# A recommender's interaction and top layers: new blocks for the on-chip tables, another order of the last two tiles, and the interaction product cut into pieces

### What does this kernel compute?

```python
e = stack([tbl_f[ids[:, f]] for f in range(26)], axis=1)          # 2048 x 26 x 128
all_emb = concatenate([r_bottom_output[:, None, :], e], axis=1)   # 27 features
gram = einsum('bfd,bgd->bfg', all_emb, all_emb)
z = gram[:, triu_i, triu_j]                                       # 351 pairs
h = concatenate([z, r_bottom_output], axis=1)                     # 479 columns
h = maximum(h @ W_top1 + b_top1, 0)                               # 512
h = maximum(h @ W_top2 + b_top2, 0)                               # 256
y = h @ W_top3                                                    # 2048 x 1
```

### What does the change do?

It has four parts. The hot tables' blocks begin at other tiles (46 picks and not 40), and tiles 14 and 15 take no hot rows by gather any more (264 gathers of one table and not 280). The tables are loaded and split in another order, and a table is first picked at its first block. The steps of the last two tiles have an order of their own: hidden2 of tiles 10 and 11 stands in tile 14's window, the layers of tiles 12 and 13 and of tile 14 stand around and behind the last interaction product, and the last two tiles share one buffer of bottom rows and pairs. Each half of an interaction product is given out in eight pieces of eight products, and after each piece (for the last tile after every second) TensorE does one step of a pick (two products) or of a layer (one product).

```diff
 HP = 125
-EVEN_A, EVEN_B = [0, 3, 7, 11], [0, 2, 5, 9, 13]
-ODD_A, ODD_B = [2, 4, 8, 12], [2, 6, 10]
 HOT = [9, 2, 21, 4, 22, 7, 8, 24, 12, 13]
-STARTS = [ODD_A, ODD_A, ODD_B, ODD_B, EVEN_A, EVEN_A, EVEN_A, [0, 2, 6, 10], EVEN_B, EVEN_B]
+STARTS = [[2, 4, 8, 12], [2, 5, 9, 13], [2, 6, 10, 14], [2, 3, 7, 11, 15], [0, 1, 5, 9, 13], [0, 3, 7, 11, 15],
+          [0, 3, 7, 11, 15], [0, 2, 6, 10, 14], [0, 1, 5, 9, 13], [0, 4, 8, 12]]
 NHOT = len(HOT)
 CUT = [TABLE_ROWS[t] // HP for t in HOT]
 COLD = [t for t in range(TABLES) if t not in HOT]
@@ -32,13 +31,13 @@
 RING = 4
 
 
-EXTRA = {0: 1, 1: 1, 14: 2, 15: 2}
+EXTRA = {0: 1, 1: 1}
 GATHERS = [(t, g) for t in range(NT) for g in range(NGROUP + EXTRA.get(t, 0))]
 ROWS_RING = 10
 
 
-LOADED = [5, 6, 8, 4, 7, 9, 0, 1, 2, 3]
-RAW_AT = ["E0", "E1", "E2", "W2", "H1", "GR", "W2", "W1", "H1", "W1"]
+LOADED = [4, 8, 7, 5, 6, 9, 0, 3, 2, 1]
+RAW_AT = ["E0", "E1", "E2", "W1", "GR", "HT", "W2", "W1", "H1", "W1"]
 
 
 def blocks():
@@ -55,15 +54,17 @@
 
 FIRST = [(n, s, tiles) for n, s, tiles in blocks() if s == 0]
 FIRST.sort(key=lambda b: LOADED.index(b[0]))
-LATER = sorted([b for b in blocks() if b[1] > 0], key=lambda b: b[1])
+LATER = sorted([b for b in blocks() if b[1] > 0], key=lambda b: (b[1], LOADED.index(b[0])))
...
+def part(c):
+
+    at = P if c == LAST else 0
+    return (c - 1 if c == LAST else c) % 2, slice(at, at + P * len(CHUNKS[c]))
...
         def tower_steps(t):
 
             steps = []
-            for c, tiles in enumerate(CHUNKS):
-                if len(tiles) == 2 and t == tiles[-1] + 1:
+            for c, tiles in enumerate(CHUNKS[:LAST - 2]):
+                if t == tiles[-1] + 1:
                     steps += [("hidden1", c, 0)]
-                if len(tiles) == 2 and t == tiles[-1] + 2:
-                    steps += [("hidden1", c, 1), ("hidden2", c, 0), ("y", c, 0)]
-                if len(tiles) == 1 and t == tiles[0] + 1:
-                    steps += [("hidden1", c, 0), ("hidden1", c, 1), ("hidden2", c, 0), ("y", c, 0)]
+                if t == tiles[-1] + 2:
+                    steps += [("hidden1", c, 1)] + ([("hidden2", c, 0), ("y", c, 0)] if c < LAST - 3 else [])
             return steps
 
+        def turns(t):
+            return [("turn", t, g) for g in range(NGROUP + EXTRA.get(t, 0))]
+
+        def picks_from(t):
+            return [("pick", p, 0) for p in range(NPICK) if PICKS[p][1] == t]
+
+
+        BESIDE = {}
+
+        def beside(gram, other, parts=1):
+
+            BESIDE[gram] = (other, parts)
+            return gram
+
         def window(t):
 
-            picks = [("pick", p, 0) for p in range(NPICK) if PICKS[p][1] == t + 1]
+            picks, tower = picks_from(t + 1), tower_steps(t)
+            late = [x for x in tower if x[0] == "y"]
+            tower = [x for x in tower if x[0] != "y"]
             steps = []
-            tower = tower_steps(t)
-            if t % 2 == 0:
-                steps = picks + tower
-            else:
-                while picks or tower:
-                    steps += picks[:1] + tower[:1]
-                    picks, tower = picks[1:], tower[1:]
-            turns = [("turn", t, g) for g in range(NGROUP + EXTRA.get(t, 0))]
-            if t >= NT - 2:
-                mixed = []
-                while turns:
-                    few = 2 if steps[1:] and steps[1][0] == "y" else 1
-                    mixed += turns[:1] + (steps[:few] if len(turns) > 1 else [])
-                    turns, steps = turns[1:], steps[few:] if len(turns) > 1 else steps
-                return mixed + steps + [("gram", t, 0), ("gram", t, 1)]
-            late = [x for x in steps if x[0] == "y"]
-            steps = [x for x in steps if x[0] != "y"]
-            middle = steps[-1:]
-            steps = steps[:-1]
+            while picks or tower:
+                steps += picks[:1] + tower[:1]
+                picks, tower = picks[1:], tower[1:]
+            steps, (first, second) = steps[:-2], steps[-2:]
             mixed = []
-            while len(turns) > 2:
-                mixed += turns[:1] + steps[:1]
-                turns, steps = turns[1:], steps[1:]
-            return mixed + turns + steps + [("gram", t, 0)] + middle + [("gram", t, 1)] + late
-
-        def prologue():
-
+            for x in turns(t):
+                mixed += [x] + steps[:1]
+                steps = steps[1:]
+            return mixed + steps + [beside(("gram", t, 0), first), first, beside(("gram", t, 1), second), second] + late
+
+        def first_window():
+
+            picks, rows = picks_from(0), turns(0)
             steps = []
-            turns = [("turn", 0, g) for g in range(NGROUP + EXTRA.get(0, 0))]
-            for p in range(len(FIRST)):
-                steps.append(("pick", p, 0))
-                if p % 2 == 1:
-                    steps += turns[:1]
-                    turns = turns[1:]
-            return steps + turns + [("gram", 0, 0), ("gram", 0, 1)]
-
-        STEPS = prologue() + [x for t in range(1, NT) for x in window(t)] + tower_steps(NT)
+            for k, x in enumerate(picks):
+                steps += [x] + (rows[k // 2:k // 2 + 1] if k % 2 == 1 else [])
+            first, second = picks_from(1)
+            return (steps + rows[len(picks) // 2:]
+                    + [beside(("gram", 0, 0), first), first, beside(("gram", 0, 1), second), second])
+
+        def last_windows():
+
+            c = LAST - 3
+            rows, picks = turns(NT - 2), picks_from(NT - 1)
+            a, b = ("gram", NT - 2, 0), ("gram", NT - 2, 1)
+            steps = [rows[0], picks[0], rows[1], picks[1]] + rows[2:] + picks[3:]
+            steps += [beside(a, picks[2]), picks[2], beside(b, ("hidden2", c, 0)), ("hidden2", c, 0), ("y", c, 0)]
+            rows = turns(NT - 1)
+            a, b = ("gram", NT - 1, 0), ("gram", NT - 1, 1)
+            x = ("hidden1", c + 1, 1)
+            steps += rows[:1] + [("hidden1", c + 1, 0)] + rows[1:] + [beside(a, x, 2), beside(b, x, 2), x]
+            steps += [("hidden2", c + 1, 0), ("hidden1", c + 2, 0), ("y", c + 1, 0), ("hidden1", c + 2, 1),
+                      ("hidden2", c + 2, 0), ("y", c + 2, 0)]
+            return steps + [("hidden1", LAST, 0), ("hidden1", LAST, 1), ("hidden2", LAST, 0), ("y", LAST, 0)]
+
+        STEPS = first_window() + [x for t in range(1, NT - 2) for x in window(t)] + last_windows()
...
-                eng.dma_start(zT[0:K, kt, 0:Q * n], src[:, 0:SHIFTS, :]).then_inc(z_in, 16)
+                eng.dma_start(zT[0:K, kt, part(c)[1]], src[:, 0:SHIFTS, :]).then_inc(z_in[c % 2], 16)
...
             def load_bottom(c):
-                n = P * len(CHUNKS[c])
                 at = P * CHUNKS[c][0]
-                sp.dma_start(botT[:, c % 2, 0:n], bottom[:, at:at + n]).then_inc(bottom_in[c % 2], 16)
+                sp.dma_start(botT[:, c % 2, :], bottom[:, at:at + CN]).then_inc(bottom_in[c % 2], 16)
...
                 if c > 0:
-                    sp.wait_ge(work_full, WORK[("hidden1", c - 1, 1)] + 1)
+                    sp.wait_ge(work_full, WORK[("hidden1", c - 2 if shared else c - 1, 1)] + 1)
...
-                if kind == "gram" and y == 1 and x + 1 < NT:
-                    stage(x + 1)
+                for t in range(NT - 1):
+                    if step == BESIDE[("gram", t, 1)][0]:
+                        stage(t + 1)
...
-                        last.then_inc(onehot_used, 1)
-                last.then_inc(feat_full, 1)
+                        if c == CUT[n] - 1:
+                            last.then_inc(feat_full, 1)
+                        elif c == hi - 1:
+                            last.then_inc(onehot_used, 1)
+                        yield
+                if p + 2 < NPICK:
+                    spread_ids(p + 2)
 
...
                         b = G * q + (G // 2) * u + m
                         last = nc.tensor.matmul(workP[32 * q:32 * q + 32, work_at(step), m * NF:(m + 1) * NF],
                                                 embT[:, b, :], embT[:, b, 0:NF], start=True, stop=True)
+                    if m == G // 2 - 1:
+                        last.then_inc(work_full, 1)
+                    if m % 2 == 1:
+                        yield
+
+            def hidden1(c, y):
+
+                step = ("hidden1", c, y)
+                n = len(CHUNKS[c]) * P
+                half, cols = part(c)
+                wait_work_free(step)
+                if y == 0:
+                    pe.wait_ge(weights_in, 16 * 5)
+                    pe.wait_ge(bottom_in[half], 16 * ((c - (c == LAST)) // 2 + 1))
+                for k in range(2):
+                    col = slice((2 * y + k) * P, (2 * y + k + 1) * P)
+                    acc = workP[:, work_at(step), k * CN:k * CN + n]
+                    nc.tensor.matmul(acc, w1_sb[:, 3, col], botT[:, half, cols], start=True, stop=False)
+                    yield
+                    if y == k == 0:
+                        pe.wait_ge(z_in[c % 2], 16 * 3 * (c // 2 + 1))
```

(118 more changed lines are left out.)

### Where does the old version spend its time?

One profiled execution on the slowest core, in us unless ns is written; L12 is line 12 of the kernel. 1 busy time (PEld: TensorE's weight loads), 2 busy tenths in 40 slices (PEclk: granted clock), 3 DMA queues, 4 the chain that ended last, 5 costly groups with the idle time before them and its releaser, 6 DMA issues.

```text
span 409.5 us, 12612 instructions
## 1 busy us (share of the span) xinstructions
PE 346.1 (85%) x5732; PEld 296.1 (72%) x5732; DVE 215.4 (53%) x171; ACT 130.9 (32%) x233; POOL 267.5 (65%) x288
## 2 busy tenths in 40 slices
PE   0877879999999999999999899999999924788426
PEld 0876867888888788787888688988887723577325
DVE  5898499896656466794668257753540110011001
ACT  3667431151424251423323341424152310304100
POOL 6777777777777777777777777777777777400000
PEclk9989899999999999999999999999999985989658
DMA  7966345163125312352216221441262253130030
GB/s 200 240 159 137 100 123 159 56 132 94 53 67 128 97 55 66 72 147 58 69 54 145 75 70 54 105 117 55 72 132 91 59 128 95 42 65 0 5 57 1
DMA packets 44996, 37.21 MB, mean 91 GB/s; under 512 B 33467, under 2 KB 38661, under 8 KB 44943
## 3 DMA queue, kind: packets, MB, share of 16 engines
q1 hardware_dynamic: 34308, 17.78, 19.0%
q0 software_dynamic: 8960, 18.37, 16.2%
q10 hardware_dynamic: 1675, 0.26, 0.4%
HBM read 30.19 MB, written 6.20 MB: 89 GB/s over the span
## 4 chain that ended last, share of the span: by engine, by line
PE 74%; DVE 8%; DMA 7%; issue 6%; SPq 2%; ACT 2%; ACTq 0%; DVEq 0%
PE featP L570 15%; PE featP L571 15%; PE workP L600 13%; PE workP L621 12%; PE workP L628 7%; PE featP L583 6%; DVE onehot L415 5%; PE workP L617 4%; DMA scratch<-gram 3%; DMA zT<-scratch 2%; DVE hot_lo L430 2%; PE idsP L543 2%; DMA embT<-table 1%; SPq L260 1%; SPq L269 1%
## 5 line engine op out<-in xcount | busy, mean ns | idle before, releaser
L344 POOL DMA_INDIRECT rows<-table,idx_all x280 | 266.6, 952 | 86.5 <-issue 82.3
L415 DVE TENSOR_TENSOR onehot<-idsP,rowid 125x1536 fp32r<-125x1536 f32 (+4 forms) x105 | 177.7, 1743 | 21.0 <-PE featP L571 19.8
L570 PE MATMUL featP<-onehot,hot_hi 125*128 125x512 f32 (+2 forms) x370 | 136.0, 374 | 12.6 <-DVE hot_lo L430 6.6
L571 PE MATMUL featP<-onehot,hot_lo 125*128 125x512 f32 (+2 forms) x370 | 132.2, 364 | 0.0
L570 PEld LDWEIGHTS featP<-onehot,hot_hi 125*128 125x128 f32 x370 | 71.7, 194 | 23.6 <-DVE hot_lo L430 7.1
L571 PEld LDWEIGHTS featP<-onehot,hot_lo 125*128 125x128 f32 x370 | 71.8, 194 | 7.4
L621 PE MATMUL workP<-zT,w_sb 126*128 126x256 f32 (+1 forms) x216 | 53.5, 389 | 21.8 <-DMA zT<-scratch 21.8
L600 PE MATMUL workP<-embT 128*32 128x27 f32 x4096 | 56.2, 198 | 17.9 <-issue 12.6
L600 PEld LDWEIGHTS workP<-embT 128*32 128x32 f32 x4096 | 47.1, 113 | 31.3 <-issue 29.1
L621 PEld LDWEIGHTS workP<-zT,w_sb 126*128 126x128 f32 x216 | 42.1, 214 | 28.5 <-DMA zT<-scratch 23.2
L350 DVE COPY gram<-workP 128x432 f32<-128x432 f32 x16 | 9.7, 607 | 98.1 <-PE workP L600 93.2
(11 more groups left out here) (31 smaller groups left out, 95.9 us busy)
## 6 DMA issues: line engine op xcount, KB each, us to landing
scratch<-gram SPq DMA_DIRECT2D x28, 189.0 KB
rows<-table,idx_all POOLq DMA_INDIRECT x280
zT<-scratch SPq DMA_DIRECT2D x21, 126.0 KB
embT<-table SPq DMA_DIRECT2D x3, 560.0 KB
w_sb<-table SPq DMA_DIRECT2D x2, 560.0 KB
w_sb<-w SPq DMA_DIRECT2D x1, 1024.0 KB
w_sb<-table SPq DMA_DIRECT2D x2, 448.0 KB
h1T<-table SPq DMA_DIRECT2D x2, 448.0 KB
```

The lines of the kernel that those rows point to most:

```text
L344: nc.gpsimd.indirect_dma_start(rows[:, slot, m, :], None, tables[(COLD + HOT)[GROUP * g + m]], bass.IndirectOffsetOnAxis(ap=idx_all[:, k, ...
L415: nc.vector.tensor_tensor(onehot[:, j % 3, 0:hi - lo, 0:cols], idsP[0:HP, p % 2, 0:cols].unsqueeze(1).to_broadcast([HP, hi - lo, cols]), r ...
L570: nc.tensor.matmul(acc, hot_hi[n][:, c, :], columns, start=c == 0, stop=False)
L571: last = nc.tensor.matmul(acc, hot_lo[n][:, c, :], columns, start=False, stop=c == CUT[n] - 1)
```

### How fast was the old version?

| what | us |
|---|---|
| time before, median of 3 runs | 413.83 (412.84 to 415.11) |
| the profiled execution's own time | 411.35 |
| its span in the profile | 409.5 |
| PE (TensorE matmul) busy | 346.1 (85%) |
| VectorE busy | 215.4 (53%) |
| ScalarE busy | 130.9 (32%) |
| GpSimd busy | 267.5 (65%) |

### What was predicted before the run?

TensorE sets the pace to 330 us, then late gathers hold the last tiles. Added picks move gram 13 from 329 to 346 us; last tiles add 20 (366), final layers 20: span 386, timed 390 us, 380 to 403 in 8 of 10.

### What happened to the run time?

The edit cost 29.1% of the run time.

The changed kernel takes 536.3 us (median of 4 runs, 534.03 to 546.16) against 414.47 us before; the ratio is 1.2907, with a 95% interval of 1.2792 to 1.3023; it leaves out the longest of the four runs, which ran at a lower granted clock (0.922; 0.939 to 0.949 in the others). The profiled execution has a span of 532.2 us, 122.7 us more than before.

A forecast was written before the change was run, and what follows sets the result against it.

The forecast's parts named there:

- hide gaps: Pieces of interaction product between picks should hide TensorE gaps like the 0.77 us one, some 8 us in all.
- one-hots that come late: A half beside a pick ends late, VectorE copies it before the next one-hot: 1.3 us every second window, 9 us.
- the gap of 0.77 us that the forecast cites: One TensorE gap in the trace of the kernel before, cited as the kind that pieces between picks should hide.
- The added picks: 16 more pairs of table and tile: about 15 us TensorE work, plus 3 us for one-tile blocks, less 2 us turns.
- Its first term: The added picks' 144 pieces of 128 columns, two products each: about 15 us more TensorE work.
- The way named for a slower time: VectorE paces the windows, picks waiting 2 to 3 us for one-hots, 35 us over 13 windows: about 418 us; slower 0.08.
- The gain at the end: Behind tile 13: gathering ends about 20 us sooner, and the last product ends near 366 us instead of 387 us.
- The sum for the first part: From gram 13 at about 346 us, tiles 14 and 15's turns, products and tiles 12 and 13's layers: about 20 us.
- The clock did stay up: In the final round trip and layers, about 20 us, the clock may stay up as other layers fill the round trip.

### Why was the prediction wrong?

It forecast 390 us where 536.3 us were measured, and the wrong way.

**The main cause: TensorE pays for every change between small and wide products.** The prediction took the pieces themselves to be free and to hide gaps (8 us gained, against 9 us for one-hots that come late). But a wide product of 512 columns takes 0.43 us right behind a piece of the interaction product and 0.23 us behind another wide one, and a piece of 16 instructions takes 0.26 us where its share of a whole half is 0.21 us. Eight pieces cost 2.0 us a half. With the halves whole and all else as changed the kernel took 458.42 us, 77.9 us less; with pieces alone put into the kernel before, in 13 of its 32 halves, it took 439.42 us, 24.2 us more than its 415.24 us. With the early layer of the next paragraph moved back, the kernel took 494.54 us in eight pieces, 437.55 us in four and 427.66 us with whole halves. The step that failed is the sum's assumption that work moved between other work keeps its price. None of the rows that the forecast used has that price, but the trace of the kernel before does, once behind each half. These rows of its chain of waits stand 2.6 us and more behind the gap of 0.77 us that the forecast cites:

```profile
228.10 0.63 PE workP L617 x2
...
230.02 0.43 PE workP L617 x2
```

Two entries of the layer take 0.63 us right behind a half and 0.43 us behind others of the layer. The Trainium skill has the rule on its page "TensorEngine Tiling (Array Packing)", section Key Properties: changing the tiling mode, not just the tile, drains TensorE. The small products here use 32 of 128 columns of the array, the wide ones all, and the trace agrees with the rule as far as it goes: 0.20 us at each change back to wide. That a drain is what happens in this time, no run here shows. The load of the first wide product's weights, 0.19 us and no longer hidden under the product before it, would account for as much; no run separates the two.

**The second cause was not in the forecast: a layer moved ahead of its data.** In even windows the change puts the first half of hidden1 behind one pick instead of behind all of them, while its rows are back from DRAM only 13.95 us after the copy of the products begins. TensorE stood idle 36.6 us for them (21.8 before, all of it in the end), and behind one such wait six entries of the layer took 2.93 us at a granted clock of 0.50 instead of 1.30 us at 1.00. With the layer behind two picks, pieces kept, the kernel took 494.54 us, 41.8 us less, and the wait was 1.0 us. Of the whole loss of 121.1 us, the pieces account for 66.9 or 77.9 us and the early layer for 41.8 or 30.8 us, by which of the two is undone first. The prediction's sum has no term for this: it did not lay the new order of the ordinary window beside the round trip that the old trace showed.

**The added picks were sized well.** It forecast 18 us of TensorE time for them. With both causes undone TensorE was busy 19.4 us more between tile 1 and tile 13 than before, though in one profile only, at a granted clock of 0.98 and not 1.00. (Its first term, 144 pieces with two products of 128 columns each, comes to 16.6 us at 0.23 us for 512 columns; it has about 15.)

**The wait for one-hots was right in kind, and small.** It forecast 1.3 us in every second window, 9 us in all. TensorE's idle time before picks for one-hots is 4.9 us in six waits in the twelve middle windows. The way named for a slower time, that VectorE paces the windows, is refuted: VectorE waited 140.2 us for TensorE.

**The gain at the end was real, and half as large as forecast.** Forecast were 40 us from tile 13's products to the end; it took 60.5 us, against 79.9 us before. Up to the end of the last interaction product it took 37.1 us where about 20 were forecast, and behind that 23.4 us, also with about 20 forecast. The sum for the first part named the turns and products of tiles 14 and 15 and the layers of tiles 12 and 13; in the trace the added picks of tile 15 alone (60 products of 128 columns at 0.11 us, an estimate of 6.8 us) and hidden2 of tiles 10 and 11 stand there as well. The clock did stay up, at 1.00 against 0.76 before.

**The gaps were not hidden.** TensorE's idle time ahead of the interaction products is 11.1 us in the middle of the changed kernel and 6.8 us before. At one such gap of 0.77 us in the changed kernel, ScalarE ends the copy of the tile's last turn at 208.57 us and the first half begins at 208.67 us: the code makes a tile's first half wait for that copy, cut or not.

With both causes undone the kernel takes 427.66 us, still 12.4 us more than before: by its profile the added picks and the idle time in the middle (24.2 us and not 7.3) outweigh the shorter end. How these 12.4 us divide was not tested.

### What carries over to other kernels?

Before work on one engine is cut into pieces between other work, look for one change from the one kind to the other in the old trace, take its price (here 0.63 us and not 0.43 for the same two entries), and multiply it by the number of changes. Longer pieces cost less, but no run here shows that pieces gain anything: the changed kernel was fastest with whole halves (427.66 us, with the later layer). When an order of steps is rewritten, lay each consumer's new place beside the round trip of its data: here two turns and one pick left TensorE idle for 6.54 of the 13.95 us.

### What did the runs show of the hardware that was not expected?

- Small products have no constant rate: 16 instructions in a piece take 0.26 us, 32 take 0.39 us, and 128 in a row 1.68 us. So the small products of four pieces of 32 (1.56 us) run no slower than those of the whole half, and there only the change back to wide products costs; in eight pieces of 16 they take 2.08 us.
- Narrow picks gained almost nothing below 256 columns: in the picks of tile 15 products of 128 columns follow each other every 0.11 us, and products of 256 columns take 0.12 us.
- TensorE's busy share hides all this: in the middle stretch with eight pieces and the later layer it was 94% busy (304.58 of 325.70 us), for the same products that took 272.28 us in four pieces, at a granted clock of 0.99 in both. Time lost between small and wide products is booked as busy.
